# A selective-scan layer with its scan inputs in PSUM, its C products on GpSimd, and its state sums as accumulating transposes

## The diff under test

1. The scan input of every unit is made by DVE, straight into two PSUM banks (`in_ps`), and the scan reads it from there and writes `st`.
2. Every product with C is made by POOL in `st`. It waits until DVE has made the next unit's input.
3. PE sums the states of both batches. It writes y with tokens on partitions, by transposes that accumulate in PSUM. The term u*D is a matmul with a diagonal matrix in the same bank.
4. The gate is projected with tokens on partitions. The gating is one DVE operation for batch 0 and two for batch 1, and its result is transposed back for the out projection.
5. The gate and up products rotate through three PSUM banks, and each of the 18 is gated by an operation of its own.
6. The convolution of batch 1 moves behind the scan of unit 6 on DVE. The other orders follow, and two groups of warm-up matmuls are gone.

```diff
-        INPUTS_ON_DVE = (0, 15)
-        TIMES_C_ON_POOL = (2, 5)
...
+            def times_c(m):
+
+                b, half = m // (2 * CT), m % 2
+                lo = (N + half * NH) * T
+                flat = st[:, m % 4].rearrange("p n t -> p (n t)")
+                pool.wait_ge(s["scan_done"], m + 1)
+
+                if m + 1 < 4 * CT and m + 1 != 2 * CT:
+                    pool.wait_ge(s["dBu_ready"], m + 2)
+                bc_copied(pool, b, NBC // 2 + NBC // 4 * (half + 1))
+                g.tensor_tensor(flat, flat, bc_sb[b][:, lo:lo + NH * T], ALU.mult).then_inc(s["mulC_done"], 1)
...
+            def inputs(m):
...
+                if m:
+                    dve.wait_ge(s["scan_done"], m)
+                bm = bc_sb[b][:, half * NH * T:(half + 1) * NH * T].rearrange("p (n t) -> p n t", n=NH)
+                v.tensor_tensor(in_ps.rearrange("p (n t) -> p n t", n=NH), bm,
+                                dtu_sb[:, b, i:i + 1, :].to_broadcast([P, NH, T]),
+                                ALU.mult).then_inc(s["dBu_ready"], 1)
+
+            def recur(m):
+
                 dve.wait_ge(s["dA_ready"], m + 1)
-                input_ready(dve, m)
-
-                v.tensor_tensor_scan(flat, dA[:, m % 4].rearrange("p n t -> p (n t)"), flat, 0.0,
+                dve.wait_ge(s["dBu_ready"], m + 1)
+                if m >= 4:
+                    dve.wait_ge(s["y_psum"], m - 3)
+                v.tensor_tensor_scan(st[:, m % 4].rearrange("p n t -> p (n t)"),
+                                     dA[:, m % 4].rearrange("p n t -> p (n t)"), in_ps, 0.0,
                                      ALU.mult, ALU.add).then_inc(s["scan_done"], 1)
...
+            def gated(q):
+
+                b, lo, hi = Y_PARTS[q]
+                dve.wait_ge(s["y_psum"], 2 * (CT * b + hi))
+                dve.wait_ge(s["sg_ready"], b + 1)
+                sg = sg_sb[:, b].rearrange("p c t -> p (c t)")[:, lo * P:hi * P]
+                v.scalar_tensor_tensor(out=sg, in0=y_ps(b, lo, hi), scalar=0.5, in1=sg,
                                        op0=ALU.mult, op1=ALU.mult).then_inc(s["yg_ready"], 1)
...
             recur(0, 0, 0)
...
+            inputs(5)
+            recur(5)
+            inputs(6)
+            recur(6)
             conv(1)
-            recur(0, 1, 1)
-            gated(0, 0)
-            times_c(0, 1, 1)
+            inputs(7)
+            recur(7)
...
             def sum_states(m):
 
-                times_c_done(pe, m)
+                b, i, half = m // (2 * CT), m // 2 % CT, m % 2
+                pe.wait_ge(s["mulC_done"], m + 1)
+                y = y_ps(b, i, i + 1)
...
+                    t_.matmul(y, u_sb[:, b, i, :], diag_D[:, i, :], start=True, stop=False)
                 for n in range(NH):
-                    last = t_.matmul(work[:, m // 2, 0:T], ident[:, :], st[:, m % 4, n, :],
-                                     start=(m % 2 == 0 and n == 0), stop=(m % 2 == 1 and n == NH - 1))
+                    last = t_.matmul(y, st[:, m % 4, n, :], ident[:, :], start=False,
+                                     stop=(half == 1 and n == NH - 1), is_transpose=True)
                 last.then_inc(s["y_psum"], 1)
...
+            for m in range(7):
+                sum_states(m)
             x_proj(1)
-            sum_states(2)
             turn_dt(1)
-            warm_up(4, ident[:, :], work[:, 3])
             turn_parts(1)
+            sum_states(7)
             dt_proj(1)
```

More of the change, by code:

```diff
@@ L46, in sem, with y_ps, yT_ps, op_ps @@
             return ctx.enter_context(nc.semaphore(name))
-        work = psum("work", [P, 4, 512])
+        work = psum("work", [P, 6, 512])
         tr_ps = psum("tr_ps", [P, 512])
-        xt_ps = psum("xt_ps", [P, 512])
-        tok_ps = psum("tok_ps", [P, 512])
         acc_ps = psum("acc_ps", [P, 512])
+        xt_ps, tok_ps = work[:, 4], work[:, 5]
         ro_ps = tok_ps[:, 0:D]
-        op_ps = tok_ps[:, D:2 * D]
-        lg_ps = xt_ps[:, 256:256 + E]
+        in_ps = work[:, 0:2].rearrange("p a k -> p (a k)")
+        def y_ps(b, lo, hi):
+            return work[:, 0 if b and lo == CT - 1 else 2, lo * P:hi * P]
+        def yT_ps(b, lo, hi):
+            return work[:, 1 if b else 3, lo * P:hi * P]
+        def op_ps(b):
+            return work[:, 2, 0:D] if b else tok_ps[:, D:2 * D]
+        def xT_ps(l, b):
+            return work[:, 1, 0:D] if l == 2 and b else xt_ps[:, 0:D]
+        def lg_ps(b):
+            return work[:, 2, D:D + E] if b else xt_ps[:, D:D + E]
+        def gu_ps(k):
+            return work[:, (3, 5, 4)[k % 3]]
         xp_ps = xt_ps[:, D:D + R + 2 * N]
@@ L216, in build @@
         rstd_ready, xn_ready, xT_psum, xT_ready = sem("rstd_ready"), sem("xn_ready"), sem("xT_psum"), sem("xT_ready")
-        INPUTS_ON_DVE = (0, 15)
-        TIMES_C_ON_POOL = (2, 5)
[L223 to L246, removed]
+        Y_PARTS = [(0, 0, CT), (1, 0, CT - 1), (1, CT - 1, CT)]
         def pT_copied(eng, b, j):
@@ L416, in _ @@
             rsqrt_rms(0)
-            inputs(0, 0, 1)
             rsqrt_var(1, 1)
[L419 to L422, removed]
+            for m in range(7):
+                times_c(m)
             rsqrt_rms(1)
[L424 to L432, removed]
+            times_c(7)
             rsqrt_var(2, 0)
-            fold(0)
-            inputs(1, 2, 0)
+            times_c(8)
+            times_c(9)
+            times_c(10)
             product(0)
-            inputs(1, 2, 1)
+            times_c(11)
             product(1)
-            fold(1)
+            times_c(12)
             product(2)
[L442 to L446, removed]
+            times_c(13)
+            product(3)
+            times_c(14)
+            product(4)
+            times_c(15)
+            product(5)
             product(6)
+            rsqrt_var(2, 1)
             product(7)
-            low(0)
-            rsqrt_var(2, 1)
-            low(1)
             product(8)
-            for p in range(2, PAIRS):
+            for p in range(PAIRS):
                 low(p)
@@ L537, in gate_exp @@
                 act.wait_ge(s["nlg_ready"], b + 1)
-                a.activation(ex[:, :], lg_ps, ACT.Exp, bias=nlg[:, b:b + 1],
+                a.activation(ex[:, :], lg_ps(b), ACT.Exp, bias=nlg[:, b:b + 1],
                              accum_out=exs[:, :]).then_inc(s["ex_ready"], 1)
@@ L546, in ffn_tanh @@
                         gate_used(act, k - 4)
-                    a.activation(tg[:, k % 4, :], work[:, k % 4, 0:I], ACT.Tanh, scale=0.5).then_inc(s["tg_ready"], 1)
+                    a.activation(tg[:, k % 4, :], gu_ps(k)[:, 0:I], ACT.Tanh, scale=0.5).then_inc(s["tg_ready"], 1)
                     if not b:
@@ L551, in ffn_tanh @@
                             act.wait_ge(s["cw_const"], 1)
-                        a.activation(up_w[:, k % 4, :], work[:, k % 4, I:2 * I], ACT.Identity,
+                        a.activation(up_w[:, k % 4, :], gu_ps(k)[:, I:2 * I], ACT.Identity,
                                      scale=cw[:, 0, k:k + 1]).then_inc(s["up_ready"], 1)
             def high(p):
-                if p < 3:
-                    act.wait_ge(s["yg_ready"], 2 * CT)
+                if p < 2:
+                    act.wait_ge(s["scan_done"], 4 * CT)
+                elif p < 3:
+                    act.wait_ge(s["y_psum"], 4 * CT)
                 else:
@@ L609, in _ @@
             bc_copy(0, 7)
+            decays(0, 1, 0)
             xT_copy(1, 1)
-            decays(0, 1, 0)
+            decays(0, 1, 1)
             conv_head(1)
             gate_tanh(1)
-            decays(0, 1, 1)
-            conv_tanh(1)
             decays(0, 2, 0)
-            squares(1)
             decays(0, 2, 1)
             decays(0, 3, 0)
+            decays(0, 3, 1)
+            conv_tanh(1)
+            squares(1)
             bc_copy(1, 0)
             softplus_exp(1)
+            yT_copy(0)
             bc_copy(1, 1)
@@ L657, in _ @@
             hT_copy(0, 3)
+            decays(1, 3, 1)
             ffn_tanh(0, 5, 0)
             ffn_tanh(0, 5, 1)
+            hT_copy(0, 4)
             ffn_tanh(0, 6, 0)
-            hT_copy(0, 4)
+            ffn_tanh(0, 6, 1)
             hT_copy(0, 5)
-            ffn_tanh(0, 6, 1)
+            high(0)
+            yT_copy(1)
             ffn_tanh(0, 7, 0)
             ffn_tanh(0, 7, 1)
-            high(0)
+            yT_copy(2)
+            hT_copy(0, 6)
             high(1)
-            hT_copy(0, 6)
             ffn_tanh(0, 8, 0)
             ffn_tanh(0, 8, 1)
+            hT_copy(0, 7)
             xT_copy(2, 1)
-            hT_copy(0, 7)
             x_high()
@@ L848, in times_c @@
[L848 to L852, removed]
-                dve.wait_ge(s["folded"], i + 1)
-                dve.wait_ge(s["y2_ready"], k)
-                v.reduce_sum(y_sb[:, :], st[:, 2 * k % 4].rearrange("p n t -> p t n"), AX.X)\
-                    .then_inc(s["y_ready"], 1)
-            def gated(b, i):
-                k = CT * b + i
```

(183 more changed lines are left out.)

157 lines of the change are left out of this document (61 added, 96 removed).

## The program it belongs to

```python
proj = x @ in_proj_w                        # 256 -> 2 * 512
hidden, gate = jnp.split(proj, 2, axis=-1)
hs = silu(causal_conv4(hidden))             # u, 512 channels
dt, Bm, Cm = split(hs @ x_proj_w)           # 128, 16, 16; each RMS-normed
dt = softplus(dt @ dt_proj_w + dt_proj_b)
dA  = exp(dt[..., None] * A)                # 512 channels x 16 states
dBu = (dt * u)[..., None] * Bm[:, :, None, :]
# for t in 128 tokens: s = dA[t] * s + dBu[t];  y[t] = sum_n s[:, n] * C[t, n]
y = (y + u * D_param) * silu(gate)
x = x + y @ out_proj_w
# then x = x + ffn(layernorm(x)): 18 gate/up/down products, top 6 of 16 experts
```

## Where the time went without the edit

| | |
|---|---|
| time, median of 3 (range) | 236.15 us (235.02 to 236.95) |
| span of the profiled execution | 233.3 us |
| busy: PE, DVE, ACT, POOL | 173.6, 177.5, 110.2, 99.2 us |
| DVE busy, 90 to 180 us | 85.3 of 90 us |
| PE granted clock, 80 to 170 us | 0.67 to 0.97 by stretches of 10 us |
| PE granted clock, 200 us to the end | 1.00 |
| chain that ended last, by engine | PE 39%, DVE 34%, issue 14%, POOL 8% |

### Its profile

One profiled execution on the slowest core, in us unless ns is written; L12 is line 12 of the kernel. 1 busy time (PEld: TensorE's weight loads), 2 busy tenths in 40 slices (PEclk: granted clock), 3 DMA queues, 4 the chain that ended last, 5 costly groups with the idle time before them and its releaser, 6 DMA issues.

```text
span 233.3 us, 2803 instructions
## 1 busy us (share of the span) xinstructions
PE 173.6 (74%) x894; PEld 138.0 (59%) x894; DVE 177.5 (76%) x259; ACT 110.2 (47%) x312; POOL 99.2 (42%) x61
## 2 busy tenths in 40 slices
PE   7999989699287083827356681975686779999994
PEld 6548745488187083727354650553364659899992
DVE  3643129589899979999999899988999875766641
ACT  2007033589357184587705044576033355576640
POOL 3000000105544336254924603697746581377630
PEclk9999999999859869788957898599799999999999
DMA  5999999920993000000000000000000000000000
GB/s 154 350 365 384 367 353 333 334 98 20 297 351 139 0 0 0 0 0 3 0 0 1 0 1 0 0 0 3 1 0 0 0 0 0 27 0 1 3 0 22
DMA packets 14704, 21.05 MB, mean 90 GB/s; under 512 B 1153, under 2 KB 9953, under 8 KB 14690
## 3 DMA queue, kind: packets, MB, share of 16 engines
q1 hardware_dynamic: 14690, 20.88, 27.3%
HBM read 20.61 MB, written 0.26 MB: 89 GB/s over the span
## 4 chain that ended last, share of the span: by engine, by line
PE 39%; DVE 34%; issue 14%; POOL 8%; ACT 3%; DMA 1%; DVEq 0%; ACTq 0%; POOLq 0%
DVE st L842 8%; PE work L1266 7%; PE acc_ps L1292 6%; PE work L1133 6%; DVE st L281 5%; DVE cg L754 3%; PE tok_ps L1157 3%; PE acc_ps L1174 2%; DVE xn_sb L700 2%; POOL bc L409 2%; PE work L1271 2%; PE tr_ps L1282 2%; POOL st L392 2%; DVE y_sb L855 2%; PE xt_ps L1184 2%
## 5 line engine op out<-in xcount | busy, mean ns | idle before, releaser
L842 DVE TENSOR_TENSOR_SCAN st<-dA,st 128x1024 f32<-128x1024 f32 x16 | 40.6, 2545 | 0.0
L532 ACT ACTIVATE dA<-dt_sb,negA_sb 128x127 f32<-128x127 f32 x128 | 38.8, 393 | 1.6 <-DVE dt_sb L827 1.6
L1271 PE MATMUL work<-big,xT_sb 128*128 128x352 f32 x72 | 26.7, 517 | 9.9 <-DVE ffn_buf L912 5.4
L1228 PE MATMUL work<-st,ident 128*128 128x128 f32 x128 | 20.8, 332 | 12.6 <-DVE st L281 12.6
L271 POOL TENSOR_TENSOR st<-probs,dtu_sb 128x1024 f32<-128x1024 f32 x7 | 20.5, 2931 | 17.4 <-DVE y_sb L855 6.7
L1228 PEld LDWEIGHTS work<-st,ident 128*128 128x128 f32 x128 | 19.9, 246 | 13.2 <-DVE st L281 13.2
L1292 PE MATMUL acc_ps<-big,ffn_buf 128*128 128x256 f32 (+1 forms) x108 | 26.1, 380 | 0.6 <-ACT ffn_buf L575 0.6
L399 POOL TENSOR_TENSOR w_lo<-big,w_hi 128x704 fp32r<-128x704 f32 x9 | 20.2, 2239 | 13.8 <-ACT w_hi L562 8.6
L1271 PEld LDWEIGHTS work<-big,xT_sb 128*128 128x128 f32 x72 | 14.7, 217 | 18.1 <-issue 13.6
L271 POOL TENSOR_TENSOR st<-bc,dtu_sb 128x1024 f32<-128x1024 f32 x7 | 17.7, 2537 | 14.1 <-DVE dtu_sb L833 8.2
L1292 PEld LDWEIGHTS acc_ps<-big,ffn_buf 128*128 128x128 f32 (+1 forms) x108 | 20.0, 190 | 3.8 <-ACT ffn_buf L575 0.9
(11 more groups left out here) (150 smaller groups left out, 368.3 us busy)
## 6 DMA issues: line engine op xcount, KB each, us to landing
big<-in_w SPq DMA_DIRECT2D x9, 704.0 KB, 8.2
big<-in_ctx_t SPq DMA_DIRECT2D x8, 512.0 KB, 8.8
big<-in_ctx_n SPq DMA_DIRECT2D x4, 1024.0 KB, 12.9
big<-in_w SPq DMA_DIRECT2D x9, 256.0 KB, 8.1
inw_sb<-in_in_w SPq DMA_DIRECT2D x1, 1024.0 KB, 12.3
big<-in_w SPq DMA_DIRECT2D x9, 96.0 KB, 7.9
outw_sb<-in_out_w SPq DMA_DIRECT2D x1, 512.0 KB, 12.8
xw_sb<-in_x_w SPq DMA_DIRECT2D x1, 320.0 KB, 9.0
```

The lines of the kernel that those rows point to most:

```text
L532: last = a.activation(dA[:, m % 4, n, 1:T], dt_sb[:, b, i, 1:T], ACT.Exp, scale=negA_sb[:, i, nn:nn + 1])
L842: v.tensor_tensor_scan(flat, dA[:, m % 4].rearrange("p n t -> p (n t)"), flat, 0.0, ALU.mult, ALU.add).then_inc(s["scan_done"], 1)
L1228: last = t_.matmul(work[:, m // 2, 0:T], ident[:, :], st[:, m % 4, n, :], start=(m % 2 == 0 and n == 0), stop=(m % 2 == 1 and n == NH - 1))
L1271: last = t_.matmul(work[:, k % 4, 0:2 * I], xT_sb[:, b, c, :], w13_sb(p)[:, c, e, :], start=(c == 0), stop=(c == KD - 1))
```

## Forecast, written ahead of the run

DVE bounded the changed stage before, and ACT would set batch 1's pace after; the last block's transposed input near 169.5 us instead of 191.7, with about 41 us unchanged on PE, gave 22 us off: 214 us, range 204 to 229.

## Measured

Run time went down by 5.3%.

The kernel now takes 223.71 us (median; 222.69 to 224.3), against 236.34 us for the kernel before in the same comparison. The ratio is 0.9469, with a 95% interval of 0.9425 to 0.9514. The profiled execution has a span of 221.6 us (233.3 before).

What follows compares the result with a forecast made beforehand.

Steps and rivals of the forecast that it cites:

- this mechanism as a condition: Scan stage on DVE: a unit costs 1.22 + 2.28 = 3.5 us if the scan from PSUM no longer suffers from POOL.
- 14 products taken off DVE: Scan stage: 14 C products leave DVE, which gets 14 more inputs of 1.22 us and stops being the limit.
- The start of batch 1: Batch 1's first scan starts near 115 us, 3 us later than the one at 112.3 us before.
- the chain up to the x projection of batch 1: Unit 6's decays end near 83 us; its scan, the 7.3 us convolution, unit 7's input, held-back product and sum precede the projection.
- The pace of batch 1: Batch 1: about 5.3 us per unit, from ACT's decays and a pair's activations and copies, about 2.1 us.
- 8 x 0.393 = 3.15 us: ACT's time for the eight decays of one unit, 0.393 us each.
- The stretch behind the last scan: Last scan to last block's transposed input: one product, one sum, a gating and out projection, about 10 us instead of 14.
- the end of the last scan: Eight units of batch 1 at 5.3 us, with routing, end near 159 us, against 177.7 before.

## Review

### Why the prediction was right, and where it was off

The change made the kernel 5.3% faster, from 236.34 to 223.71 us. The forecast was faster, by about 22 us, at 214 us with a range of 204 to 229. So the direction and the range held, and the forecast gain was 1.7 times the measured one.

**The main cause: DVE's scans and POOL's products no longer block each other.** In the kernel before, 14 C products took DVE 30.2 us, where one takes 1.23 us when POOL is still; the 16 scans took 40.6 us instead of 36.5; and the convolution of batch 1 took 7.3 us, and 3.2 us in the kernel after. Those three alone are 21 us of waiting (13.0, 4.1 and 4.1), counted as busy, on an engine that was busy for 124.9 of the 132 us from 53 to 185 us. A unit of batch 1 then took 9.0 us; after the change it takes 5.6. Undoing one thing shows it: with only the scan input put back into SBUF, and all else as after, the kernel took 243.59 us, a ratio of 1.0255 to the kernel before. In its trace a POOL product that starts 0.03 us behind a scan takes 4.40 us instead of 2.35, and DVE's next input 3.31 us instead of 1.23. The forecast had this mechanism as a condition, that a scan with its input in PSUM no longer suffers from POOL, and it held: all 16 scans take 2.27 to 2.29 us. What the four reductions and most of the gating, which the change also takes off DVE, are worth by themselves was not tested. They can't carry the gain alone: the kernel of 243.59 us has them off DVE too.

The Trainium skill has this in the page "SBUF — State Buffer", section "SBUF: two separate sides": the port pair that DVE and GpSimd share is "an **exclusive lock**, not a bandwidth split", taken by a GpSimd operation, or by a DVE operation with two SBUF inputs or in a mode that uses both of its ports, and whoever comes second waits for the whole instruction of the first. The traces agree: 4.40 us is the scan's 2.29 plus most of the product's own 2.35. With one of the scan's two inputs in PSUM the product takes 2.35 us beside it.

**That DVE had to be relieved of the C products was wrong.** The forecast counted 14 products taken off DVE as a gain. With all 16 on DVE, and the scan inputs in PSUM, the kernel took 224.26 us, a ratio of 0.9428 (0.9386 to 0.9469), which can't be told from the 0.9469 of the whole change. What POOL takes off DVE is given back in waits for ACT (11.1 us in front of the scans, and 0.8 us with the products on DVE). What matters is that the products and the scans don't exclude each other: either POOL makes them beside a scan with one operand in PSUM, or DVE makes them all. With all products on DVE and the inputs in SBUF the kernel took 227.3 us (0.9617), and its four lengthened scans met a small POOL product.

**The start of batch 1** was put at 115 us, 3 us later than before; it was 118.3 us, 6 us later. The forecast named the chain up to the x projection of batch 1 (convolution behind unit 6, then the held-back product, its sum) and by its own terms puts that projection near 97 us (83 + 2.3 + 7.3 + 1.2 + 2.3 + 0.9); it began at 96.2, by some luck, since the convolution took 3.2 us and not the assumed 7.3, and other steps more. What was too short is the rest, which had no terms: the forecast leaves about 18 us from the x projection to the first scan, and it took 22.1 us (30.2 before), 17.7 of them behind the reciprocal root. PE stood at a granted clock of 0.50 from 92 to 100.5 us (the lower level, 1.2 GHz) and 0.69 from there to the first scan, so a sum took 1.91 us instead of 1.04 at the full clock. With the convolution two and a half units earlier the kernel took 216.15 us, and the marks behind it moved by 9.1 to 9.2 us. So the late convolution costs about 9 us of the gain.

**The pace of batch 1** was forecast at 5.3 us for a unit (5.5 with the routing), set by ACT, and measured at 5.6 us with the routing in it: nearly the right number from the wrong engine, which is luck. ACT's eight decays take 2.44 us and not 8 x 0.393 = 3.15 us, since successive ones overlap (one starts every 0.29 us; the 38.8 us that the profile before gives for all 128 is 2.4 us for eight as well). So ACT needs about 4.5 us for a unit with its pair (2.44, four activations of 0.3 to 0.4, copies of 0.37 and 0.26), and waits for the rest. PE's sums set little of it either: with seven of eight transposes of batch 1's sums left out, five of the seven steps from scan to scan stayed as they were to 0.01 us, one shrank by 1.2 us and one grew by 0.6, and PE waited for POOL's product instead. What is left is the ring through all engines that a pair passes (PE's product, ACT's tanh, DVE's gating behind an input and a scan, POOL's product behind a C product, PE's transpose). That it is this ring is read from the waits and from that experiment, not shown by one of its own.

**The stretch behind the last scan**, up to the transposed input of the last block, was the step that failed: 10 us were forecast, before it took 14.0, and it took 20.1. The forecast followed only the chain of the last unit, as if PE were free for it. But batch 0's expert pairs had fallen behind the faster scans, and in PE's fixed order their products stand between the last unit's: 24 of their 72 gate and up matmuls ran in this stretch, and 16 before. The last two sums and the turning back of the gated result, which the change gives to PE, are another 2.4 us of it. The sum of the last unit started 3.6 us behind its product, and the part of the out projection behind it ran at 174.5 us. PE was busy for 17.5 of the 20 us (10.5 of 14 before), and the chain that ended last, which reaches back to 149 us, has 26% of the span on PE and about 5% on everything else. Letting the first pair through earlier shortened the way from batch 1's first scan to this point by 3.1 us in the trace, but the times (ratio 0.9389, interval 0.9318 to 0.9461) don't separate it from the 0.9469 of the whole change. So what fills the stretch is shown by the trace, and what an earlier pair would gain is open.

In sum, the forecast put the end of the last scan at 159 us, and it was 160.0: the start came 3 us later than forecast, the eight units with their routing took 41.7 us instead of 44, and the two errors cancelled by luck. The last stretch took 10 us more than forecast. 22 less 1 less 10 is 11 us; the transposed input came 11.6 us earlier than before.

### What to carry to other kernels

Before giving POOL a share of DVE's work, look at what both have in SBUF at the same time: compare the length of one operation beside POOL with that of the same operation when POOL is still, because busy time hides the wait. If both must run together, put one of the DVE operation's two inputs into PSUM and start POOL's operation right behind its start, or leave all of it to DVE. Mind the operation that fills PSUM too: here one with both inputs in SBUF, begun while POOL multiplied, took 2.07 us instead of 1.23. And when the bounding engine is made faster by a third, look for the work of the other engines that was woven into its old pace: here batch 0's expert pairs took back 6 us behind the last scan.

### What the runs showed of the hardware that I had not expected

- A 128x1024 scan with its second input in PSUM takes as long as with both in SBUF and POOL still: 2.29 us. The multiplication that writes its input takes 1.23 us into PSUM and 1.22 us into SBUF.
- In the kernel before, even small DVE operations with one array as input waited for POOL: the addition of 1 to a 128x512 array, begun 0.33 us behind a POOL product of 2.54 us, took 2.50 us, against 0.43 us after.
- Eight transposes of 128x128 that accumulate in one PSUM region took 1.04 us at the full clock and 1.91 us at the half one.
- In the kernel with one transpose for eight, a wait of PE of 2.41 us was followed by 3 us at a granted clock of 0.50, in which four matmuls took 2.55 us instead of 1.35. In the one with the C products on DVE the same four took 2.55 us behind a wait of 2.95 us.
